# Half of the MLP's first up group among the heads' last steps, the second unit's gate around the modulation, value buffers written by memsets

## What was changed

- The body of the gate and up groups is cut into functions: `products` (one chunk, or part of it), `modulate`, `gate_ready`, `up_ready`, `up_group`.
- In step 27 of the attention (`UP_AHEAD`) TensorE does the first chunk of the MLP's first up group, 12 matmuls; the last turn of the outputs comes in step 30, behind it.
- At the start of the MLP TensorE does the other up chunk, the first gate chunk of unit 0, the transposes of the modulation, the second gate chunk, the first gate chunk of unit 1, and then the modulation's products of unit 0; then the rest of unit 1's gate and its up.
- The low part of unit 1's gate weights is made by VectorE, ahead of the modulation rows, no longer by GpSimd.
- The modulation rows are written in three copies by one instruction for each slot; the high part of the stack is written where it is used, without a copy.
- The value buffers are written by GpSimd memsets: one of 128x2112 and two strided ones of ones in each of two buffers.

```diff
         self.y_ps = before.y_ps.after(per_tile) if before else Signal(sem(tag + "_y_done"))
         self.acc_r = before.acc_r.after(per_tile) if before else Signal(sem(tag + "_y_added"))
 
+    def products(self, pe, u, q, which, k, chunks=range(DC)):
+
+        g, n, p = self.g, self.tokens, buffer_of(self.items[u])
+        more = self.mod is not None and which == 0
+        to = g["bank"][:, 2 * (q % 2) + which, k * n:(k + 1) * n]
+        for d in chunks:
+            at = (which * DC + d) * UH + (q % self.groups + k) * P
+            for m, (w, a) in enumerate(((g["w_hi"], self.xT_hi), (g["w_hi"], self.xT_lo), (g["w_lo"], self.xT_hi))):
+                last = pe.matmul(to, w[p][:, at:at + P], a[:, d, :], start=d + m == 0 and (k == 0 or not more),
+                                 stop=d == DC - 1 and m == 2 and not more)
+        return last
+
+    def modulate(self, pe, u, q):
+
+        b_stack, m_stack = self.mod
+        n = self.tokens
+        for k in range(self.chunks):
+            at = u * UH + (q % self.groups + k) * P
+            last = pe.matmul(self.g["bank"][:, 2 * (q % 2), k * n:(k + 1) * n], b_stack[:, at:at + P], m_stack[:],
+                             start=False, stop=k == self.chunks - 1)
+        self.g_ps.mark(last)
+
+    def gate_ready(self, pe, u, q):
+        pe.wait_ge(self.g["gate_l"], self.items[u] + 1)
+        self.sil_r.wait(pe, q - 1)
+
+    def up_ready(self, pe, u, q):
+        pe.wait_ge(self.g["up_l"], self.items[u] + 1)
+        self.hid_r.wait(pe, q - 1)
+
+    def up_group(self, pe, u, q):
+        self.up_ready(pe, u, q)
+        for k in range(self.chunks):
+            last = self.products(pe, u, q, 1, k)
+        self.u_ps.mark(last)
+
     def gate_up_group(self, pe, u, q, between=None):
 
-        g, n, item = self.g, self.tokens, self.items[u]
-        bank, p = g["bank"], buffer_of(item)
-        for which in (1, 0) if self.mod is not None and u == 0 else (0, 1):
-            pe.wait_ge((g["gate_l"], g["up_l"])[which], item + 1)
-
-            (self.sil_r, self.hid_r)[which].wait(pe, q - 1)
-            more = self.mod is not None and which == 0
-            if more and u == 0:
-                self.mod[2](pe)
-            for k in range(self.chunks):
-                c = q % self.groups + k
-                to = bank[:, 2 * (q % 2) + which, k * n:(k + 1) * n]
-                passes = [(w[p], a, d) for d in range(DC) for w, a in
-                          ((g["w_hi"], self.xT_hi), (g["w_hi"], self.xT_lo), (g["w_lo"], self.xT_hi))]
-                for m, (w, a, d) in enumerate(passes):
-                    at = (which * DC + d) * UH + c * P
-                    last = pe.matmul(to, w[:, at:at + P], a[:, d, :], start=m == 0 and (k == 0 or not more),
-                                     stop=m == len(passes) - 1 and not more)
-            if more:
-                b_stack, m_stack, _, ready = self.mod
-                if u == 0:
-                    ready(pe)
-                for k in range(self.chunks):
-                    at = u * UH + (q % self.groups + k) * P
-                    last = pe.matmul(bank[:, 2 * (q % 2), k * n:(k + 1) * n], b_stack[:, at:at + P], m_stack[:],
-                                     start=False, stop=k == self.chunks - 1)
-            (self.g_ps, self.u_ps)[which].mark(last)
-            if between is not None and which == 0:
-                between()
+        self.gate_ready(pe, u, q)
+        for k in range(self.chunks):
+            last = self.products(pe, u, q, 0, k)
+        if self.mod is not None:
+            self.modulate(pe, u, q)
+        else:
+            self.g_ps.mark(last)
+        if between is not None:
+            between()
+        self.up_group(pe, u, q)
 
     def gate_up(self, pe, u):
         for q in range(u * self.groups, (u + 1) * self.groups):
...
 TURN = 8
 FINISH = 9
 
+UP_AHEAD = HEADS + LAG + PRODUCT + 1
+
 
 def phase_attention(s_, sem, g, att):
 
...
         place_max(2)
         place_max(3)
 
-    def clear_values(pool):
+    def clear_values(pool, step):
 
         g["moe"].y_ps.wait(pool, T * SHARED)
         for w in (g["w_hi"], g["w_lo"]):
-            pool.dma_start(w[1][:, 0:2 * VW], i["values"].bitcast(F32R).partition_broadcast(P)).then_inc(v_0, 16)
+            flat = w[1][:, 0:2 * VW].bitcast(F32)
+            step(pool.memset(flat, 0.0))
+            for h in range(2):
+                last = pool.memset(flat.rearrange("p (b h c) -> p b h c", h=2, c=2 * UC)[:, :, h, UC * h + RK], 1.0)
+        last.then_inc(v_0, 1)
 
     def constants(pool):
         step = linked(pool, g["pool_chain"])
...
 
     def gpsimd(pool):
         step = linked(pool, g["pool_chain"])
-        clear_values(pool)
+        clear_values(pool, step)
         pool.wait_ge(ml["a_h"], 1)
         pool.tensor_tensor(ml["A_split"][:, :, 1, :], att.A[:], ml["A_split"][:, :, 0, :].bitcast(F32), ALU.subtract)\
             .then_inc(ml["a_l"], 1)
...
                 turn_out(due(s, LAG + TURN, GB))
             if due(s, LAG + PRODUCT) is not None:
                 product(due(s, LAG + PRODUCT))
+            if s == UP_AHEAD:
+                pe.wait_ge(mx_r, SLOTS * HEADS)
+                g["ml_units"].up_ready(pe, 0, 0)
+                g["ml_units"].products(pe, 0, 0, 1, 0)
 
     def scalar(act):
         def normalise(t):
...
         act.wait_ge(k_l, GB)
         for j in range(GH):
             place(act, K, 2, k_lo, j, k_in[j])
-        act.wait_ge(v_0, 32)
+        act.wait_ge(v_0, 1)
 
         def values_hi(kt):
             act.wait_ge(u_p, kt + 1)
...
     x, bank, ident, tg, mod, ml = g["x"], g["bank"], g["ident"], g["tg"], g["mod"], g["ml"]
     m_rows = ml["m_rows"]
 
-    m_stack, m_hi = (g["over"]("ml_m_" + name, [96, NO], F32R, "xT_lo", k * NO) for k, name in enumerate(("stack", "hi")))
+    m_stack = g["over"]("ml_m_stack", [96, NO], F32R, "xT_lo")
 
     th_r, m_r, mt_p = sem("ml_tanh_ready"), sem("ml_m_ready"), sem("ml_mT_done")
     mh_r, ms_r, out_s = sem("ml_m_hi_ready"), sem("ml_m_stack_ready"), Signal(g["blocks"].cleared, 16)
...
         pe.wait_ge(ml["b_l"], 48)
 
     units = Units(sem, "ml", g, range(MLP_FIRST, MLP_FIRST + MLP_UNITS), OWN, (ml["xT_hi"], ml["xT_lo"]),
-                  lambda u, t: tg[:, 3:4], mod=(ml["b_stack"], m_stack, turn_modulation, modulation_ready), before=g["moe"])
+                  lambda u, t: tg[:, 3:4], mod=(ml["b_stack"], m_stack), before=g["moe"])
+    g["ml_units"] = units
 
     def sync(sp):
 
...
         out_s.wait(sp, 16 * SLOTS)
 
     def gpsimd(pool):
-        for u in range(1, MLP_UNITS):
+        for u in range(2, MLP_UNITS):
             gate_lo(pool, g, MLP_FIRST + u)
 
     def scalar(act):
...
         act.wait_ge(g["at_mod"], 1)
         act.activation(mod[:], mod[:], ACT.Tanh).then_inc(th_r, 1)
         act.wait_ge(mt_p, 1)
-        act.activation(m_hi[:], bank[0:96, 6, 0:NO], ACT.Copy).then_inc(mh_r, 1)
+        act.activation(m_stack[:], bank[0:96, 6, 0:NO], ACT.Copy).then_inc(mh_r, 1)
         units.split_down(act, 1)
         units.run_scalar(act)
 
     def tensor(pe):
 
-        pe.wait_ge(g["at_max"], SLOTS * HEADS)
-        units.gate_up(pe, 0)
-        for u in range(MLP_UNITS):
+        units.u_ps.mark(units.products(pe, 0, 0, 1, 1))
+        units.gate_ready(pe, 0, 0)
+        units.products(pe, 0, 0, 0, 0)
+        turn_modulation(pe)
+        units.products(pe, 0, 0, 0, 1)
+        units.gate_ready(pe, 1, 1)
+        units.products(pe, 1, 1, 0, 0)
+        modulation_ready(pe)
+        units.modulate(pe, 0, 0)
+        units.products(pe, 1, 1, 0, 1)
+        units.modulate(pe, 1, 1)
+        units.up_group(pe, 1, 1)
+        units.down(pe, 0)
+        for u in range(1, MLP_UNITS):
             if u + 1 < MLP_UNITS:
                 units.gate_up(pe, u + 1)
             units.down(pe, u)
...
     def vector(dve):
         step = linked(dve, g["vector_chain"])
 
+        gate_lo(dve, g, MLP_FIRST + 1)
         dve.wait_ge(th_r, 1)
-        step(dve.scalar_tensor_tensor(m_rows[:, :, 0, 0:RK], mod[:], MOD_SCALE, ml["ha"][:], ALU.mult, ALU.mult))
-        dve.tensor_copy(m_rows[:, :, 1, 0:RK], m_rows[:, :, 0, 0:RK])
-        dve.tensor_copy(m_rows[:, :, 2, 0:RK], m_rows[:, :, 0, 0:RK]).then_inc(m_r, 1)
+        for k in range(SLOTS):
+            last = dve.scalar_tensor_tensor(m_rows[:, k, :, 0:RK], mod[:, k].unsqueeze(1).broadcast_to([P, 3, RK]), MOD_SCALE,
+                                            ml["ha"][:, k].unsqueeze(1).broadcast_to([P, 3, RK]), ALU.mult, ALU.mult)
+        last.then_inc(m_r, 1)
         up_lo(dve, g, MLP_FIRST + 1)
         dve.wait_ge(mh_r, 1)
-        dve.tensor_copy(m_stack[0:64], m_hi[0:64].bitcast(F32))
-        dve.tensor_tensor(m_stack[64:96], bank[64:96, 6, 0:NO], m_hi[64:96].bitcast(F32), ALU.subtract)\
+        dve.tensor_tensor(m_stack[64:96], bank[64:96, 6, 0:NO], m_stack[64:96].bitcast(F32), ALU.subtract)\
            .then_inc(ms_r, 1)
         dve.wait_ge(ml["residual"], 1)
```

## The computation

```python
residual = hidden_states
x = _rmsnorm(hidden_states, ln1_w)
attn = _attention(x, Wq, Wk, Wv, Wo)          # 16 heads of 32, causal
mod = MOD_SCALE * jnp.tanh(attn @ A)          # A: 512 x 16
h = _rmsnorm(residual, ln2_w)
gate_pre = h @ W_in_base.T + mod * (h @ A) @ B
gate = jax.nn.silu(gate_pre)
up = h @ W_up_base.T
mlp_out = gate * up @ W_down.T                # F_ = 2048
return residual + mlp_out
```

## The kernel as it stood

| | before |
|---|---|
| time, median of 3 runs (lowest to highest) | 411.53 us (411.16 to 411.85) |
| the profiled execution: own time / span of the slowest core (core 6) | 410.26 us / 408.4 us |
| busy: TensorE, VectorE, ScalarE, GpSimd | 77%, 71%, 56%, 36% of the span |
| chain that ended last, by engine | PE 67%, DVE 18%, ACT 5%, DMA 4% |
| GpSimd's two transfers to the value buffers | 1056 KB each, 7.4 and 12.8 us to landing |

### Profiler output for the unedited kernel

How to read it: one execution, slowest core, us unless ns; L and a number is a source line. 1 busy time by engine, 2 the same in 40 slices (tenths; PEclk the granted TensorE clock), 3 DMA queues, 4 the chain that set the end, 5 groups by cost and what they waited for, 6 DMA issues and landing times.

```text
span 408.4 us, 5298 instructions; the slowest of 8 cores (400.7 to 408.4 us)
## 1 busy us (share of the span) xinstructions
PE 313.3 (77%) x1686; PEld 263.7 (65%) x1686; DVE 291.0 (71%) x644; ACT 227.0 (56%) x409; POOL 146.9 (36%) x313
## 2 busy tenths in 40 slices
PE   3600004499999999999967992799789989999996
PEld 1200004258887777777747851688579989999995
DVE  0699999847688989878743948533588875866654
ACT  2689997553735655745576466731157856355420
POOL 4367772524401443143106655770015021423300
PEclk9955555779999888888885575588689998999999
DMA  6799500361599999589964490387923076462001
GB/s 141 256 368 270 173 1 0 91 216 70 184 294 334 280 299 331 194 272 287 294 226 132 111 295 7 98 186 163 208 54 66 2 238 225 156 223 88 2 0 51
DMA packets 19083, 70.32 MB, mean 172 GB/s; under 512 B 3962, under 2 KB 4794, under 8 KB 15162
## 3 DMA queue, kind: packets, MB, share of 16 engines
q1 hardware_dynamic: 16224, 51.41, 41.6%
q0 software_dynamic: 2640, 17.53, 14.0%
q10 hardware_dynamic: 192, 1.05, 1.2%
HBM read 54.48 MB, written 10.75 MB: 160 GB/s over the span
## 4 chain that ended last, share of the span: by engine, by line
PE 67%; DVE 18%; ACT 5%; DMA 4%; issue 2%; ACTq 2%; POOL 2%; SPq 0%; DVEq 0%; POOLq 0%
PE bank L649 17%; PE bank L970 10%; DVE gr_junk L570 8%; PE bank L679 8%; PE bank L1017 6%; PE bank L1871 5%; PE bank L1976 3%; DMA at_raw<-in_Wv 2%; PE bank L1415 2%; ACTq L1753 2%; PE bank L440 2%; PE bank L1396 2%; PE bank L1961 1%; DVE bl_hT_lo L1004 1%; PE bank L1934 1%
## 5 line engine op out<-in xcount | busy, mean ns | idle before, releaser
L279 DVE TENSOR_TENSOR unit_lo<-unit_raw,unit_hi 128x1024 fp32r<-128x1024 f32 x65 | 87.9, 1391 | 6.4 <-ACT unit_hi L274 4.7
L270 ACT ACTIVATE unit_hi<-unit_raw 128x1024 fp32r<-128x1024 f32 x50 | 50.1, 1056 | 1.7 <-DMA unit_raw<-in_moe_w,ro_weights_at 1.6
L279 POOL TENSOR_TENSOR unit_lo<-unit_raw,unit_hi 128x1024 fp32r<-128x1024 f32 x10 | 24.7, 2470 | 59.5 <-ACT unit_hi L270 59.5
L454 PE MATMUL bank<-ident,gr_sim 128*128 128x128 f32 x32 | 5.2, 337 | 47.4 <-DVE gr_sim L592 47.4
L483 ACT ACTIVATE gr_junk<-gr_sim,gr_mid 128x512 bf16<-128x512 f32 x48 | 34.7, 723 | 3.9 <-POOL gr_mid L525 1.5
L649 PE MATMUL bank<-ml_xT_hi,unit_hi 128*128 128x256 f32 x128 | 36.5, 285 | 0.0
L649 PE MATMUL bank<-ml_xT_lo,unit_hi 128*128 128x256 f32 x128 | 36.2, 283 | 0.0
L649 PE MATMUL bank<-ml_xT_hi,unit_lo 128*128 128x256 f32 x128 | 36.2, 283 | 0.0
L454 PEld LDWEIGHTS bank<-ident,gr_sim 128*128 128x128 f32 x32 | 5.0, 251 | 47.6 <-issue 47.6
L1036 POOL CAST unit_hi<-unit_raw 128x1024 fp32r<-128x1024 f32 x13 | 14.6, 1123 | 57.7 <-PE bank L1017 35.5
L693 ACT ACTIVATE h_hi<-hidden 128x512 fp32r<-128x512 f32 x12 | 7.6, 633 | 32.4 <-DVE hidden L731 32.4
(11 more groups left out here) (339 smaller groups left out, 974.5 us busy)
## 6 DMA issues: line engine op xcount, KB each, us to landing
unit_raw<-in_moe_w SPq DMA_DIRECT2D x10, 1536.0 KB, 12.1
unit_raw<-in_mlp_w SPq DMA_DIRECT2D x8, 1536.0 KB, 8.8
rows_by_expert<-bl_kept SPq DMA_DIRECT2D x1, 3840.0 KB, 27.8
bl_kept<-rows_by_expert SPq DMA_DIRECT2D x15, 256.0 KB, 6.8
outputs_by_expert<-bl_out SPq DMA_DIRECT2D x15, 256.0 KB, 4.5
at_K<-h_hi SPq DMA_DIRECT2D x8, 256.0 KB, 6.9
unit_hi<-in_values POOLq DMA_DIRECT2D x1, 1056.0 KB, 7.4
unit_lo<-in_values POOLq DMA_DIRECT2D x1, 1056.0 KB, 12.8
```

The lines of the kernel that those rows point to most:

```text
L270: act.activation(g["w_hi"][buffer_of(u)][:, part], raw[:, part], ACT.Copy).then_inc(ready, 1)
L279: return eng.tensor_tensor(g["w_lo"][buffer_of(u)][:, part], g["raw"][raw_of(u)][:, part], g["w_hi"][buffer_of(u)][:, part].bitcast(F32), ...
L454: last = pe.matmul(bank[:, t, q * P:(q + 1) * P], S[:, q, t * P:(t + 1) * P], ident[:], start=True, stop=True)
```

## Expected

The prediction took TensorE to bound the kernel where the change acts. It summed 411.5 - 0.7 (gap) - 0.6 (clock), with about 0 each for VectorE's difference and the memsets, to 410.2 us, range 408.9 to 411.6.

## Timing with the edit

Faster: a run takes 0.83% less time than it did.

| | before | after |
|---|---|---|
| time, median (lowest to highest) | 411.73 us (405.56 to 420.59), 42 runs | 409.01 us (402.58 to 426.96), 42 runs |
| ratio of the times | | 0.9917, 95% interval 0.9887 to 0.9946 |
| the profiled execution: own time / slowest core | 410.26 / 408.4 us | 410.47 / 408.4 us |

The kernel became faster by 0.83% (0.54% to 1.13%), which is 3.4 us of 411.7 (2.2 to 4.7). In some executions the cores of a die have a lower granted clock for a while (in the profiled one of after cores 4 and 5 between about 266 and 293 us, in that of before cores 6 and 7), so the ratio leaves out those that this made slow, and stretches are compared core by core, with rows of core 2, which was undisturbed in both profiles. The plain medians in the table are 2.7 us apart.

A forecast was written before the change was run, and what follows sets the result against it.

The forecast's parts named there:

- the odds given to the clock: First up group of the MLP: about even odds that the low clock's 1.5 us go; expected -0.6 us.
- the size of the filled gap: TensorE ahead of the last turn of the heads' outputs: twelve moved matmuls fill 0.73 us of idle, -0.7 us.
- the case in which the clock stays up: First up group: 1.5 us go, then about 0.4 us of wait for the modulation comes up; 1.1 us net.
- VectorE's addition is no longer held: Ahead of the modulation rows: the 1.96 us addition gets short, paying for most of VectorE's new difference; about 0.
- The memsets, about 0: Value buffers: memsets on GpSimd, which has slack, replace two transfers that landed long before anyone needed them; about 0.
- the 5.7 forecast as a bound: Value buffers: memsets of 2112 columns, twice, take at most 5.7 us on GpSimd.
- The way to a slower kernel: Ahead of the projections: long memsets hold VectorE 2 us or more while the low clock stays, 412.8 us; slower 0.09.

## Afterwards

### Why the time fell by more than was forecast

The forecast was 410.2 us, 1.3 us less than before, range 408.9 to 411.6. Measured were 409.0 us, at the edge of that range, and a ratio to the kernel before of 0.9917 (0.9887 to 0.9946), or 3.4 us less: over twice the change that was forecast. The traces place 2.05 us of it. Of the 2.1 us that the forecast missed, 0.6 are the error of one step, the odds given to the clock, and 0.1 the size of the filled gap; the other 1.4 us were found in no trace.

**The main cause**: in step 27 of the attention, twelve matmuls of the MLP fill TensorE's idle time ahead of the last turn of the outputs, and with it filled the granted clock no longer falls to 0.50 (1.2 GHz) for 3.4 us in the MLP's first group. The stretch from the attention's last product of probabilities and values to the MLP's first down matmul went from 16.01 to 13.96 us, 13.93 to 13.99 on all eight cores. The rest of the change without these twelve matmuls left it at 16.0 us, with the low clock on eight of eight cores. The twelve matmuls alone took the low clock away on eight of eight, and so did twelve matmuls added that nobody reads, which made the stretch 0.65 us shorter although they are more work. Over all profiled executions, the low clock came in this stretch on 22 of the 24 cores of kernels with the gap, and on none of the 40 without it. The page "TensorE: Matmul & The Clock Gate" of the Trainium skill says in its section "What's actually happening" that a monitor sets TensorE's clock by how busy the engine has been of late. The traces agree in the main: TensorE was busy 1.92 of the 2.65 us up to the end of the last turn where the clock then fell, and 3.17 of 3.17 where it stayed; two cores kept it after the thin stretch too.

**The condition**: the clock alone is worth 0.65 us. With the twelve matmuls alone the stretch was 15.35 us, and TensorE waited 1.6 us for the modulation rows, which VectorE makes; the two cores that kept their clock with the gap open took 15.36 and 15.38. Only with the first gate chunk also ahead of the modulation's transposes did it come to 14.18 us, and with the whole change to 13.96; in that last 0.2 us lie half of the second unit's gate ahead of the modulation's products and a stack made with one copy less, which no run parted. The rest of the change was worth nothing while the clock was low (16.0 us), since TensorE then came to the rows no sooner than they were made. Alone, the twelve matmuls show a third of the gain, and the rest of the change none.

Point by point:

- *TensorE's 0.73 us gap fills, -0.7 us.* Right for the whole change: 0.84 us, by twelve matmuls of 1.37 us for a stretch that grew by 0.53. With the twelve matmuls alone it was worth nothing beyond the clock, as the wait for the rows took it up (15.35 us, against 15.36 with the gap open and the clock kept).
- *The low clock goes with about even odds and gives back 1.5 us, of which a wait for the modulation takes 0.4: -0.6 us on average.* This is the step that failed, and it accounts for 0.6 us of the miss. The net size given for the case in which the clock stays up was right (1.1 us forecast, 1.2 measured); the odds were not. It goes on every core in each of five kernels that fill the gap. The trace of before had the evidence: the first group took 4.2 to 4.4 us, where 2.8 is full clock, on all cores but core 7, behind the same gap. That spoke for the gap as the cause; that filling it would be enough, no trace had shown yet. I let the one core that kept its clock weigh as much as the others, and forecast the mean of two cases instead of the likelier one.
- *VectorE's addition is no longer held, which pays for the difference it takes over, about 0.* Right in the sum: the addition went from 1.96 to 0.19 us and the new difference takes 1.23; with GpSimd keeping the difference the transposes started 6.18 us behind the last product, and 6.22 with the change. But the short addition brought forward VectorE's last round for `mod` only by 0.7 us (it began 3.28 us behind the last product, and 4.00 with the addition held), because it then waits for the last turn; the rest was paid by shorter writes of the rows and by the tanh, which now runs beside the difference. The page "SBUF — State Buffer" of the Trainium skill, section "Who interferes with whom", says that a VectorE operation on two tensors that both lie in SBUF contends with GpSimd's reads of SBUF. The trace agrees: 1.96 us beside GpSimd's difference, 0.19 us without.
- *The memsets, about 0.* Not contradicted, but not shown to that size: with the memsets alone in the kernel before, the ratio was 0.9993 (0.9953 to 1.0033), whose interval reaches 1.9 us. They took 1.86 us each, 4.1 us in all with the ones, under the 5.7 forecast as a bound. The way to a slower kernel, that they hold VectorE, did not come: its operation beside one took 0.69 us, as without. That operation isn't held beside a GpSimd difference either, so the comparison with the held addition was not tested.

**What stays open**: the traces place 2.05 us (0.50%), the timed ratio says 0.83%, and its interval ends at 0.54%. No run found a second place. The mean span of single cores, which is steadier than the slowest of eight, speaks for the smaller number. Over cores with a mean granted clock above 0.84 it was 402.4 us for the kernel before (35 executions) and, timed beside it, 400.6 us for the changed kernel with the two transfers put back (12 executions), 1.8 us less; that kernel has the same 13.96 us in the stretch, and its timed ratio was 0.9944 (0.9904 to 0.9984), or 2.3 us. The changed kernel itself had 400.7 (44 executions, made at another time), 1.7 us less. So the 1.4 us beyond the traces may be the scatter of the slowest core; a part by the memsets isn't excluded by the intervals (with them alone the mean span of single cores was 402.2 us, against 402.6 timed beside it). This was not settled. Had the forecast taken the clock as certain, with the two sizes measured here, it would have been 411.5 - 0.8 - 1.2 = 409.5 us.

### What to carry to other kernels

Where a group of matmuls takes longer than its like, look at the granted clock of its stretch and then at what TensorE did in the microseconds ahead of it: a small gap in thin work can cost more by the clock behind it than by its own length. Fill such a gap with work from the far side, and look at once at which producer TensorE will then outrun, as the clock's gain turned into a wait here until independent work was moved ahead of that wait too. To find out whether a gap costs by the clock, put useless work into it: if the stretch gets shorter with work added, it does. Count the cores on which the trace shows it before giving odds.

### What the runs showed of the hardware

- The clock fell to 0.50 for 3.4 us, at most 1.2 us behind a stretch in which TensorE's longest single idle was 0.73 us (busy 1.92 of 2.65 us). In the kernel before with the first up chunk moved ahead and nothing else, TensorE stood idle for 1.6 us further on, twice that length, between two dense groups, and the clock stayed at 1.00 on all eight cores. So the longest gap alone doesn't decide.
- The same gap doesn't always do it: two of 24 cores kept the full clock (core 7 before, 15.36 us in the stretch; core 0 with the memsets alone, 15.38). On both, TensorE then waited 0.7 us for the rows of the modulation, so that the clock which was kept showed as 0.65 us and not as 1.6.
